# Edge network with residual layer norm: x_i gathered into the held rows, and b2 added in PSUM by ScalarE

## The edit

The gather of x_i writes straight into the row of `hold` where the result will be made, and TensorE turns x_i from there; the tile `xi`, both forms of `add_residual` and the semaphore `residual` go. `hold` grows from 21 to 23 slots, and a gather waits for the scatter that last used its slot. The bias b2, now one column for each half of the features, is added by ScalarE in place to layer 2's two banks in PSUM once a group's layer 2 is done; VectorE's scan waits for it. So each message carries b2 into the sum, as in the reference.

```diff
@@ -40,7 +40,7 @@
 SLOTS = 5
 ACT_ROWS = 3
 FILL_STEPS = 20
-HOLD = FILL_STEPS + 1
+HOLD = FILL_STEPS + 3
 AHEAD = 3
 FIRST_BLOCKS = 7
 
@@ -114,7 +114,6 @@
         w2_raw = hold[:, HOLD - 3].rearrange("p t f -> p (t f)").rearrange("p (c n) -> p c n", c=HC)
         tail = hold[0:TAIL, HOLD - 7]
 
-        xi = sb("xi", [P, 2, TILES, FEAT], F32)
         xj = sb("xj", [P, 2, TILES, FEAT], F32)
         xt_hi = sb("xt_hi", [P, 2, KC, GROUP], F32R)
         xt_lo = sb("xt_lo", [P, 2, KC, GROUP], F32R)
@@ -126,7 +125,7 @@
         node = sb("node", [P, SLOTS, NODE_ROWS, FEAT], F32)
 
         ident = sb("ident", [P, P], F32)
-        b2_row = sb("b2_row", [P, FEAT], F32)
+        b2_col = sb("b2_col", [P, MC], F32)
         b1_col = sb("b1_col", [P, HC], F32)
         eps = sb("eps", [P, 1], F32)
         ends_same = sb("ends_same", [1, EROWS], F32)
@@ -171,7 +170,7 @@
         scattered = [sem(f"scattered{slot}") for slot in range(HOLD)]
         xt_turned = sem("xt_turned")
         xt_hi_done, xt_lo_done = sem("xt_hi_done"), sem("xt_lo_done")
-        residual = sem("residual")
+        biased = sem("biased")
         l1_done, l2_done = sem("l1_done"), sem("l2_done")
         h_done, h_lo_done = sem("h_done"), sem("h_lo_done")
         summed = sem("summed")
@@ -329,14 +328,17 @@
 
             def gather_start(s, par):
                 wait(pool, xt_turned, KC * (s - 2) + KC)
-                wait(pool, residual, (s - 2) + 1)
+                if s == HOLD - 7:
+                    pool.wait_ge(tail_out, 16)
+                if s >= HOLD:
+                    pool.wait_ge(scattered[s % HOLD], 16 * TILES * (s // HOLD))
 
             def gather(s, par, part):
 
-                rows, landing, first = (xi, xi_in, TILES) if part < 2 else (xj, xj_in, 0)
+                rows, landing, first = (hold[:, s % HOLD], xi_in, TILES) if part < 2 else (xj[:, par], xj_in, 0)
                 for t in range(2 * (part % 2), 2 * (part % 2) + 2):
                     nc.gpsimd.indirect_dma_start(
-                        rows[:, par, t], None, x,
+                        rows[:, t], None, x,
                         bass.IndirectOffsetOnAxis(ap=take[:, s, first + t:first + t + 1], axis=0))\
                         .then_inc(landing[par], 16)
 
@@ -347,26 +349,16 @@
                     hold[:, s % HOLD, t], None, bounds_check=NODES - 1, oob_is_err=False)\
                     .then_inc(scattered[s % HOLD], 16)
 
-            def add_residual(s, par):
-
-                wait(pool, xi_in[par], landed(s, par, 16 * TILES))
-                nc.gpsimd.tensor_tensor(hold[:, s % HOLD], xi[:, par],
-                                        b2_row[:, :].unsqueeze(1).broadcast_to([P, TILES, FEAT]),
-                                        ALU.add).then_inc(residual, 1)
-
             pool.wait_ge(cols_ready, 2)
             for s in range(2):
                 gather_start(s, s)
                 for part in range(HC):
                     gather(s, s, part)
-            pool.wait_ge(b2_in, 16)
 
             def step(u, par, phase):
                 gathers = live(u + 2) and not (u < 0)
                 blocks = parts(step_blocks(u, phase))
                 rows = row_parts(u, phase)
-                if phase == "fill" and live(u):
-                    add_residual(u, par)
                 if gathers:
                     gather_start(u + 2, par)
                 for c in range(HC):
@@ -399,9 +391,9 @@
                           src[FULL * EROW:EDGES].rearrange("(q e) -> q e", q=1)).then_inc(src_in, 16)
             act.dma_start(w1_raw, W1.rearrange("(k p) n -> p k n", p=P)).then_inc(w1_in, 16)
             act.dma_start(w2_raw, W2.rearrange("(c p) n -> p c n", p=P)).then_inc(w2_in, 16)
-            with nc.allow_non_contiguous_dma(reason="512 biases, once"):
+            with nc.allow_non_contiguous_dma(reason="768 biases, once"):
                 act.dma_start(b1_col[:, :], b1.rearrange("(c p) -> p c", p=P)).then_inc(b1_in, 16)
-            act.dma_start(b2_row[:, :], b2.partition_broadcast(P)).then_inc(b2_in, 16)
+                act.dma_start(b2_col[:, :], b2.rearrange("(m p) -> p m", p=P)).then_inc(b2_in, 16)
 
             def root(blk):
                 b, slot, _ = blk
@@ -437,6 +429,13 @@
                 nc.scalar.activation(h_hi[:, c], l1[:, c % 2], ACT.Relu, bias=b1_col[:, c:c + 1])
                 nc.scalar.activation(l1[:, c % 2], l1[:, c % 2], ACT.Relu, bias=b1_col[:, c:c + 1])\
                     .then_inc(h_done, 1)
+
+            def add_bias(s, par):
+
+                act.wait_ge(l2_done, HC * s + HC)
+                for m in range(MC):
+                    nc.scalar.activation(l2[:, par, m], l2[:, par, m], ACT.Identity, bias=b2_col[:, m:m + 1])\
+                        .then_inc(biased, 1)
 
             def edge_root(s, par):
                 act.wait_ge(e_var, s + 1)
@@ -475,11 +474,14 @@
             nc.scalar.activation(t_std[:, :], t_stats[:, :, 2], ACT.Sqrt, bias=eps[0:TAIL, :], scale=1.0 / FEAT)\
                 .then_inc(tail_root, 1)
             act.wait_ge(b1_in, 16)
+            act.wait_ge(b2_in, 16)
 
             def step(u, par, phase):
                 blocks = parts(step_blocks(u, phase))
                 rows = row_parts(u, phase)
                 for c in range(HC):
+                    if c == 2 and live(u - 1):
+                        add_bias(u - 1, 1 - par)
                     if live(u + 1) and live(u):
                         split_x(u + 1, 1 - par, c)
                     for blk in blocks[c][:1]:
@@ -533,10 +535,10 @@
                 elif k == 2:
                     pe.wait_ge(xj_in[par], landed(s, par, 16 * TILES))
                 wait(pe, xt_lo_done, KC * s + k - 1)
-                rows = xi if k < 2 else xj
+                rows = hold[:, s % HOLD] if k < 2 else xj[:, par]
                 for t in range(TILES):
                     last = nc.tensor.transpose(turn[:, k % 2, t * P:(t + 1) * P],
-                                               rows[:, par, t, (k % 2) * P:(k % 2 + 1) * P], ident[:, :])
+                                               rows[:, t, (k % 2) * P:(k % 2 + 1) * P], ident[:, :])
                 last.then_inc(xt_turned, 1)
 
             def layer1(s, par, c):
@@ -716,15 +718,6 @@
             nc.vector.scalar_tensor_tensor(out=t_shift[:, :], in0=t_stats[:, :, 1], scalar=-1.0, in1=t_rstd[:, :],
                                            op0=ALU.mult, op1=ALU.mult).then_inc(tail_ready, 1)
 
-            def add_residual(s, par):
-                dve.wait_ge(xi_in[par], landed(s, par, 16 * TILES))
-                slot = s % HOLD
-                if s >= HOLD:
-                    dve.wait_ge(scattered[slot], 16 * TILES * (s // HOLD))
-                nc.vector.tensor_tensor(hold[:, slot], xi[:, par],
-                                        b2_row[:, :].unsqueeze(1).broadcast_to([P, TILES, FEAT]),
-                                        ALU.add).then_inc(residual, 1)
-
             def split_h(s, c):
                 dve.wait_ge(h_done, HC * s + c + 1)
                 nc.vector.tensor_tensor(h_lo[:, c], l1[:, c % 2], h_hi[:, c].bitcast(F32),
@@ -732,10 +725,10 @@
 
             def segment_sums(s, par):
 
-                dve.wait_ge(l2_done, HC * s + HC)
                 dve.wait_ge(same_in[par], landed(s, par, 16))
                 wait(dve, turned_back, 2 * s)
                 for m in range(MC):
+                    dve.wait_ge(biased, MC * s + m + 1)
                     wait(dve, summed, MC * (s - 1) + m + 1)
                     first = s == 0
                     nc.vector.tensor_tensor_scan(
@@ -746,12 +739,12 @@
             def last_sums(half):
 
                 if half == 0:
-                    dve.wait_ge(l2_done, HC * LAST + HC)
                     dve.wait_ge(same_in[0], landed(LAST, 0, 16))
                     wait(dve, turned_back, 2 * LAST)
                 cut = slice(half * GROUP // 2, (half + 1) * GROUP // 2)
                 before_cut = (half * GROUP // 2 - 1) % GROUP
                 for m in range(MC):
+                    dve.wait_ge(biased, MC * LAST + m + 1)
                     dve.wait_ge(summed, MC * (LAST - 1 + half) + m + 1)
                     nc.vector.tensor_tensor_scan(
                         sums[:, m, cut], same[:, 0, cut], l2[:, 0, m, cut], sums[:, m, before_cut:before_cut + 1],
@@ -760,7 +753,6 @@
             def rows_before_norm(s, par, half):
 
                 dve.wait_ge(turned_back, 2 * s + half + 1)
-                dve.wait_ge(residual, s + 1)
                 slot = s % HOLD
                 bank = l2[:, 1 if s == LAST else par, half].rearrange("p (t f) -> p t f", f=FEAT)
                 for t in range(2):
@@ -813,8 +805,6 @@
                         block_scale(before(blk))
                     if c == 1 and live(u - 2):
                         edge_scale(u - 2, par)
-                    if c == 0 and phase != "fill" and live(u):
-                        add_residual(u, par)
                     if live(u):
```

(1 more changed line is left out.)

## The program it belongs to

```python
x_i = x[tgt]
x_j = x[src]
feat = jnp.concatenate([x_i, x_j - x_i], axis=-1)
h = jax.nn.relu(feat @ W1 + b1)        # 512 -> 512
msg = h @ W2 + b2                      # 512 -> 256
out = jax.ops.segment_sum(msg, tgt, num_segments=num_nodes)
deg = jax.ops.segment_sum(jnp.ones((msg.shape[0], 1)), tgt, num_segments=num_nodes)
agg = out / (deg + 1e-08)
result = layernorm(x + agg)            # over 256 features, eps 1e-5
```

## Baseline

| | |
|---|---|
| median of 3 runs | 1008.93 us (1007.52 to 1009.77) |
| profiled execution | 1009.0 us, span 1007.2 us, mean granted clock 0.983 |
| busy: TensorE matmul, VectorE, ScalarE, GpSimd | 945.7, 720.0, 630.5, 698.4 us |
| chain that ended last, by engine | PE 77%, issue 6%, DMA 5%, POOL 4%, ACT 4%, DVE 3% |
| sum of x_i and b2 on GpSimd (L353) | 20 times, median 2392 ns |
| the same on VectorE (L724) | 29 times, median 1214 ns |
| gathers of x_i and of x_j (L338) | 196 each, mean 974 and 1003 ns to issue |

### Its profile

How to read it: one execution, slowest core, us unless ns; L and a number is a source line. 1 busy time by engine, 2 the same in 40 slices (tenths; PEclk the granted TensorE clock), 3 DMA queues, 4 the chain that set the end, 5 groups by cost and what they waited for, 6 DMA issues and landing times.

```text
span 1007.2 us, 14153 instructions
## 1 busy us (share of the span) xinstructions
PE 945.7 (94%) x4715; PEld 790.4 (78%) x4715; DVE 720.0 (71%) x1339; ACT 630.5 (63%) x1235; POOL 698.4 (69%) x711
## 2 busy tenths in 40 slices
PE   2599999999999999999999999999999999999991
PEld 1478888888888888878888888888888888888891
DVE  5669999999989989875666566565566656556553
ACT  3777777787788788665565555555555555555551
POOL 6557667666666666467777777777777777777743
PEclk9799999999999999999999999999999999999995
DMA  7998999889889989722223223323323332333311
GB/s 237 307 321 298 313 312 310 315 304 311 318 300 322 321 296 318 258 81 73 78 77 88 87 88 93 96 92 94 101 93 95 99 102 92 99 104 100 99 57 42
DMA packets 65557, 181.04 MB, mean 180 GB/s; under 512 B 14245, under 2 KB 22074, under 8 KB 65484
## 3 DMA queue, kind: packets, MB, share of 16 engines
q1 hardware_dynamic: 35416, 108.99, 30.7%
q0 software_dynamic: 28224, 69.34, 22.5%
q10 hardware_dynamic: 1844, 1.81, 0.6%
HBM read 110.91 MB, written 76.94 MB: 187 GB/s over the span
## 4 chain that ended last, share of the span: by engine, by line
PE 77%; issue 6%; DMA 5%; POOL 4%; ACT 4%; DVE 3%; POOLq 0%; ACTq 0%; SPq 0%; DVEq 0%
PE l L552 15%; PE l L548 15%; PE l L550 15%; PE turn L538 8%; PE l L564 7%; PE l L562 7%; PE l L563 7%; DMA xj<-in_x_dram,take 4%; PE l L580 3%; POOL out_dram L345 2%; POOL xj L338 1%; ACT l L438 1%; POOL xi L338 1%; ACT hold L457 1%; DVE n_stats L652 1%
## 5 line engine op out<-in xcount | busy, mean ns | idle before, releaser
L548 PE MATMUL l<-xt_hi,w_hi 128*128 128x512 f32 (+1 forms) x784 | 315.1, 402 | 0.0
L552 PE MATMUL l<-xt_hi,w_lo 128*128 128x512 f32 (+1 forms) x784 | 306.6, 391 | 0.0
L550 PE MATMUL l<-xt_lo,w_hi 128*128 128x512 f32 (+1 forms) x784 | 306.0, 390 | 0.0
L437 ACT ACTIVATE h_hi<-l,b_col 128x512 fp32r<-128x512 f32 x196 | 134.5, 686 | 262.3 <-PE l L552 261.7
L730 DVE TENSOR_TENSOR h_lo<-l,h_hi 128x512 fp32r<-128x512 f32 x196 | 135.3, 690 | 194.1 <-ACT l L438 194.1
L345 POOL DMA_INDIRECT out_dram<-hold,put x196 | 210.1, 1072 | 74.7 <-issue 57.3
L338 POOL DMA_INDIRECT xi<-in_x_dram,take x196 | 190.9, 974 | 76.6 <-issue 47.2
L338 POOL DMA_INDIRECT xj<-in_x_dram,take x196 | 196.6, 1003 | 53.8 <-issue 46.3
L418 ACT ACTIVATE node<-node,n_shift,n_rstd 128x256 f32<-128x256 f32 x294 | 155.1, 594 | 46.8 <-DVE n_shift L666 46.6
L552 PEld LDWEIGHTS l<-xt_hi,w_lo 128*128 128x128 f32 x784 | 147.9, 189 | 31.3
L671 DVE TENSOR_TENSOR xt_lo<-turn,xt_hi 128x512 fp32r<-128x512 f32 x196 | 133.4, 681 | 52.5 <-ACT xt_hi L432 52.1
(11 more groups left out here) (76 smaller groups left out, 874.7 us busy)
## 6 DMA issues: line engine op xcount, KB each, us to landing
node<-in_x_dram SPq DMA_DIRECT2D x97, 512.0 KB, 6.0
out_dram<-node SPq DMA_DIRECT2D x97, 512.0 KB, 4.8
same<-same_dram SPq DMA_DIRECT2D x49, 128.0 KB, 3.3
xi<-in_x_dram,take POOLq DMA_INDIRECT x196, 2.9
xj<-in_x_dram,take POOLq DMA_INDIRECT x196, 3.4
out_dram<-hold,put POOLq DMA_INDIRECT x196, 2.4
hold<-in_L_gnn_W_dram ACTq DMA_DIRECT2D x1, 1024.0 KB, 11.1
hold<-in_L_gnn_W_dram ACTq DMA_DIRECT2D x1, 512.0 KB, 15.5
```

The source lines that it names most:

```text
L548: nc.tensor.matmul(l1[:, c % 2, cut], w1_hi[:, k, cols], xt_hi[:, par, k, cut], start=(k == 0), stop=False)
L550: nc.tensor.matmul(l1[:, c % 2, cut], w1_hi[:, k, cols], xt_lo[:, par, k, cut], start=False, stop=False)
L552: last = nc.tensor.matmul(l1[:, c % 2, cut], w1_lo[:, k, cols], xt_hi[:, par, k, cut], start=False, stop=(k == KC - 1))
```

## Forecast, written ahead of the run

The prediction took TensorE to bound the kernel on both sides of the change. Fill 1, scatter -7 and end +2.8 summed to -3.2 us, so 1005.7 us, between 1001.5 and 1012.

## Timing with the edit

Change in run time: +0.74%.

The changed kernel takes 1016.30 us (median of 4 runs, 1015.64 to 1017.55) against 1009.22 us for the kernel before in the same comparison: a ratio of 1.0074, with a 95% interval of 1.0060 to 1.0088. It is slower, by about 7 us. Its profiled execution took 1016.95 us, with a span of 1014.8 us, 7.6 us longer than before.

The account below looks back on a forecast made before the run.

Parts of the forecast that it names:

- The fill: Node blocks normalised, 60 to 440 us: ScalarE's two added operations fit, VectorE scans start later; 1 us of TensorE waits allowed.
- the 89% of VectorE: Fill, 60 to 440 us: VectorE busy 338.32 of 380 us, cited as 89% busy in the way to the slower side.
- strongest way to the other side: Fill: VectorE 0.5 us behind in each of 20 steps; half the x_j wait goes; 1017.7 us; slower overall 0.18.
- The scatter stage: 460 to 970 us: without VectorE's addition GpSimd has slack, most of TensorE's 7.9 us x_j wait goes; 7 us gained.
- The 0.85 us a step: Scatter stage: VectorE's addition holds up GpSimd this much, from one issue of 1.93 us against a mean of 1.08.
- The end: After the last matmul: ScalarE reaches the last bias only behind four rows; last scans and everything behind move by 2.8 us.

## Looking back

### Why the prediction was wrong: the wait at the scan had no slack to go to

The prediction was 1005.7 us, faster, with a range of 1001.5 to 1012 us; the kernel took 1016.3 us. It had three terms.

**The fill: 1 us allowed, 13.5 us lost, and 1.7 us more in the step at its end. This step failed.** It argued that ScalarE, busy 77% of the fill, has room for two bias operations in each step, and allowed little for VectorE's later scans. The first half holds: with two operations of the same shape at the same place in ScalarE's program, whose result nobody waited for, the kernel took 998.0 us, as without the bias (998.3 us; both leave b2 out of the result). The second half does not, and it is the main cause of the measured outcome: VectorE stands still at the scan until ScalarE has come to the bias, 1.12 us in each step with five node blocks and 0.28 us in each with four, and VectorE had no room for it. Taking away that wait, with ScalarE's operations kept, brought the kernel from 1016.3 to 998.0 us, and adding the bias alone to the kernel before brought that from 1009.6 to 1026.8 us. The 1.7 us go with a fall of TensorE's granted clock in that step, told at the end.

What misled was the 89% of VectorE, read as 11% of slack. In the kernel before, most of the rest was waits too, in the groups of VectorE between 60 and 440 us (busy, mean | idle before, releaser):

```profile
L671 DVE TENSOR_TENSOR xt_lo<-turn,xt_hi 128x512 fp32r<-128x512 f32 x80 | 54.5, 681 | 14.4 <-ACT xt_hi L432 14.1
L730 DVE TENSOR_TENSOR h_lo<-l,h_hi 128x512 fp32r<-128x512 f32 x79 | 54.4, 688 | 18.5 <-ACT l L438 18.5
...
L664 DVE RECIPROCAL n_rstd<-n_std 128x4 f32<-128x4 f32 x87 | 14.7, 169 | 3.7 <-ACT n_std L409 3.7
```

14.1 + 18.5 + 3.7 = 36.3 us of its 41.7 idle us (380 - 338.3) are hand-overs from ScalarE inside the step, a few tenths each. They come back in every step, and a later scan does not use them up: of the 2.9 us in a pair of a five-block and a four-block step, 2.7 were still there beside the 1.4 at the scans. In a step with two blocks' rows on ScalarE ahead of the bias, VectorE's work and its waits then came to 20.3 us, more than the 19.0 that TensorE needs. The pair of steps grew from 38.0 to about 39.45 us, and VectorE's waits in the pair from 2.9 to 4.1 us; with the bias one place earlier in ScalarE's program, ahead of both blocks' rows, from 38.0 to 38.7 and from 2.9 to 3.6 us. The step grows about as VectorE's waits do, which speaks for VectorE as the engine that paces it. That last kernel took 1005.4 us (0.9946 to 0.9974 of the kernel before): the scan no longer waited, but the reciprocal for the block's root did, 11.3 us in place of 3.7.

The prediction had named this as its strongest way to the other side, VectorE behind by 0.5 us in each of 20 steps. It was in the right place and of nearly the right size (13.5 us against 10), and given too little weight. That this rival's total, 1017.7 us, came so near to the 1016.3 is luck in part: it gave the scatter stage a gain of 4 us, and 11.5 were measured, while the fill with its last step lost 15.2 in place of 10. The slack of the second engine could have been counted in one step of the timeline, operation by operation, in place of reading it from the busy share.

**The scatter stage: 7 us forecast, 11.5 us gained.** The mechanism was right. VectorE's addition of b2 to x_i held up GpSimd, whose issues filled the stage, and with it went the waits of TensorE for x_j. In the kernel before, 40 issues overlap an addition, with a mean of 1.43 us, and the other 336 stay below 1.04 us; with an addition of the same shape put back, of which nobody made use, the changed kernel took 1026.3 us, and 9.8 of the 11.5 us were lost again. The rest was not taken apart. The Trainium skill, on the page "SBUF — State Buffer", section "SBUF: two separate sides", says that VectorE and GpSimd share a pair of SBUF ports as an exclusive lock, which a VectorE operation with two SBUF inputs takes only against a GpSimd operation that reads SBUF. The traces agree that such an operation, the addition, can hold GpSimd up: an issue that began beside it took up to 1.95 us in place of 0.99. In the same section the Trainium skill tells of a probe in which a `tensor_tensor` on VectorE did not stall a DMA. For these indirect transfers the traces differ, and they decide: in the kernel before, all 26 issues that began beside an addition took more than 1.3 us, and none of the 336 with no addition beside them took more than 1.03. Each of these issues also takes its row numbers from a tile in SBUF; whether that read or the writing had to wait, no run here shows.

The size was off because the gain was taken from the waits alone (7.9 us): a step with a wait of about 0.6 us for x_j was 19.8 to 19.9 us long, and without it 19.0. The 0.85 us a step by which the addition was said to hold up GpSimd came from one issue, one of the longest; over the stretch it is about 0.65 (an estimate: 40 issues, each 0.44 us above 0.99 on average, over 27 additions).

**The end: 2.8 us forecast, 2.8 us lost.** This step held. ScalarE came to the last bias behind four finished rows, and the last scans waited 2.85 us for it. With the bias one place earlier in ScalarE's program, ahead of these rows, the end grew by 0.3 us only.

### What to carry to other kernels

A share of busy time is no slack: an engine that hands operands back and forth with another inside a step can pace it at 89%. One more hand-over then cost nearly its whole wait here (1.4 us of new waits in a pair of steps, and the pair 1.45 us longer), while work that nobody waited for cost next to nothing. When an operation moves to an engine with room, look at what stands ahead of it in that engine's program at the place where it goes, and at who waits for its result there. When an engine is bound by the issue of its transfers, look for operations of a neighbour beside which these issues take longer.

### What the runs showed of the hardware beyond that

A short wait of TensorE cost more than the view of waits shows: 0.77 us of wait stood in fill steps that were 1.3 us longer, and about 0.6 us of wait in scatter steps that were 0.8 us longer. The starts of the matmuls in the traces account for most of it. A layer's matmul is drawn 0.39 us long, and the next one starts 0.23 us after it; two turns start 0.11 us apart. Where TensorE waited 0.77 us, the two turns started 1.04 us apart, which is 0.93 us lost. Another 0.25 us went at the first turn of the sums, which waited for the late scan and started 0.48 us after the matmul ahead of it. In a scatter step with a wait of 0.72 us, the turn of x_j started 1.11 us after the matmul ahead, in place of 0.23.

Of VectorE's operations in the scatter stage, the addition alone made GpSimd's issues longer. In the kernel before, the 336 issues beside which no addition ran stood beside its splits, scans, statistics and row scalings, and none took more than 1.03 us. An addition that began while an issue was already running did not stretch it either: in the three kernels with an addition there, the 39 such issues took 1.02 us at most, one of them with 0.81 us of the addition beside it.

The step over the end of the fill was 22.7 to 22.8 us in the three kernels whose scan waited for the bias at the place of the change, and 21.0 to 21.2 us in the four others. In the first the granted clock fell, as the engines by stretch of the changed kernel show:

```profile
440.00:445.00 5.00, 5.00 (x25) 4.00 (x23) 2.40 (x6) 3.44 (x7) 0.56 (x1) 1.00 0.21 83
445.00:450.00 5.00, 3.12 (x13) 2.43 (x12) 3.29 (x6) 4.71 (x10) 2.69 (x3) 0.81 0.33 93
450.00:455.00 5.00, 5.00 (x20) 4.07 (x19) 2.73 (x5) 2.73 (x5) 3.78 (x5) 0.85 0.28 76
```

TensorE had waited 0.77 us at 436 us and 1.88 us at 447 us. From 448.06 to 451.47 us the clock was then at 0.50, the lower of its two levels (1.2 in place of 2.4 GHz), with TensorE busy all the time: 3.4 us at half speed are 1.7 us lost (layer matmuls started 0.43 us apart there, in place of 0.23). With the bias one place earlier it waited 0.31 us at 428 us and 1.88 us at 439 us, and the clock stayed at 1.00. So the same wait cost some 1.7 us more in the one kernel than in the other. What else the clock hangs on was not tried.
